# Key transposes moved from TensorE to a transposing DMA in a linear-attention and soft-tree layer

**Profile.** The page is one execution under the profiler, slowest core; times in us unless marked ns, Lnnn a source line. Parts: engine busy times, 40 slices in busy tenths (PEclk is TensorE's granted clock), DMA queues, the critical chain, the costliest instruction groups (busy, mean ns, idle before and its releaser), DMA issues.

```text
span 1271.4 us, 48688 instructions
## 1 busy us (share of the span) xinstructions
PE 1244.6 (98%) x22173; PEld 1105.0 (87%) x22173; DVE 810.3 (64%) x2186; ACT 622.4 (49%) x1007; POOL 374.3 (29%) x590
## 2 busy tenths in 40 slices
PE   5899999999999999999999999999999999999997
PEld 5789888898988989889898988989889898898986
DVE  4675766757576574765757666575765758657473
ACT  4563654536446363653636445364553636536361
POOL 3424232132421413223142321324214132231320
PEclk9899999999999999999999999999999999999999
DMA  6000001000000000001000010000000000000000
GB/s 223 19 3 19 19 2 35 3 18 20 10 28 3 19 19 10 28 3 36 2 19 19 3 35 3 19 20 10 28 3 19 19 18 20 2 19 3 19 3 18
DMA packets 21597, 25.91 MB, mean 20 GB/s; under 512 B 1025, under 2 KB 19728, under 8 KB 21392
## 3 DMA queue, kind: packets, MB, share of 16 engines
q1 hardware_dynamic: 21392, 22.82, 5.5%
HBM read 14.43 MB, written 8.39 MB: 18 GB/s over the span
## 4 chain that ended last, share of the span: by engine, by line
PE 97%; DVE 1%; ACT 1%; DMA 1%; SPq 0%; issue 0%; DVEq 0%
PE s_pair L655 25%; PE w_pair L655 20%; PE o_pair L667 9%; PE s_pair L667 9%; PE o_pair L765 6%; PE kv_pair L740 5%; PE o_pair L779 5%; PE s_pair L729 5%; PE w_pair L709 4%; PE w_pair L702 4%; PE w_pair L689 3%; DMA ffn_tok<-in_L_ffn_Wout_w_dram 1%; DVE snaps L585 0%; SPq L267 0%; PE o_pair L655 0%; ACT ex L407 0%
## 5 line engine op out<-in xcount | busy, mean ns | idle before, releaser
L329 POOL TENSOR_SCALAR_AFFINE_SELECT aT<-aT 64x512 f32<-64x512 f32 x256 | 167.6, 655 | 833.0 <-ACT aT L434 824.7
L655 PE MATMUL w_pair<-xnT,wk 128*128 128x512 f32 x768 | 205.7, 403 | 0.7 <-ACT k_tok L420 0.7
L655 PE MATMUL s_pair<-xnT,wq 128*128 128x512 f32 x756 | 194.0, 392 | 0.0
L434 ACT ACTIVATE aT<-s_pair 128x512 f32<-128x512 f32 x128 | 76.4, 597 | 238.3 <-PE s_pair L729 238.3
L585 DVE TENSOR_TENSOR snaps<-kv_pair,snaps 128x65 f32<-128x65 f32 x768 | 173.3, 226 | 26.4
L520 DVE SCALAR_TENSOR_TENSOR kT<-w_pair,bias_one,ex 128x512 f32<-128x512 f32 x128 | 96.2, 751 | 122.7 <-ACT ex L410 122.6
L655 PEld LDWEIGHTS s_pair<-xnT,wq 128*128 128x128 f32 x756 | 142.1, 188 | 31.4
L655 PE MATMUL s_pair<-wv,xnT 128*128 128x512 f32 x648 | 168.7, 395 | 0.0
L410 ACT ACTIVATE ex<-ex 128x512 f32<-128x512 f32 x256 | 161.8, 632 | 8.1
L407 ACT ACTIVATE ex<-w_pair,neg_bias 128x512 f32<-128x512 f32 x130 | 89.5, 689 | 148.5 <-PE w_pair L655 148.5
L655 PEld LDWEIGHTS w_pair<-xnT,wk 128*128 128x128 f32 x768 | 136.1, 188 | 26.6 <-ACT k_tok L420 1.0
(11 more groups left out here) (105 smaller groups left out, 1953.7 us busy)
## 6 DMA issues: line engine op xcount, KB each, us to landing
x_in<-in_L_attn_x_dram SPq DMA_DIRECT2D x16, 512.0 KB, 3.9
out_dram<-y_buf SPq DMA_DIRECT2D x32, 256.0 KB, 2.1
stage<-in_L_attn_Wv_dram SPq DMA_DIRECT2D x2, 512.0 KB, 8.0
stage<-in_L_attn_Wk_dram SPq DMA_DIRECT2D x2, 512.0 KB, 9.6
stage<-in_L_attn_Wq_dram SPq DMA_DIRECT2D x2, 512.0 KB, 10.8
stage<-in_L_attn_Wo_dram SPq DMA_DIRECT2D x2, 512.0 KB, 9.1
bv_all<-in_L_attn_bv_dram SPq DMA_DIRECT2D x1, 512.0 KB, 8.6
ffn_tok<-in_L_ffn_Wq_dram SPq DMA_DIRECT2D x1, 256.0 KB
```

Source lines behind the costliest of these rows:

```text
L329: pool.affine_select(out=part, in_=part, compare_op=ALU.is_ge, fill=0.0, base=0, pattern=[[0, 2 * CH], [1, D]], channel_multiplier=-1).the ...
L434: act.activation(aT[:, n % 2].rearrange("p h c q -> p h (c q)"), s_pair[:, :, 0:CH * D], ACT.Copy).then_inc(s_copied, 1)
L655: last = pe.matmul(dst, l, r, start=i == 0, stop=i == len(steps) - 1)
```

**Timings so far.**

- median of 3 runs: 1275.3 us (1274.66 to 1280.37)
- profiled execution: 1273.15 us, span 1271.4 us
- PE busy: 1244.6 us (98%)
- PE weight loads busy: 1105.0 us (87%)
- DVE busy: 810.3 us (64%)
- ACT busy: 622.4 us (49%)
- POOL busy: 374.3 us (29%)
- chain that ended last: PE 97%, DVE 1%, ACT 1%, DMA 1%
- mean granted TensorE clock: 0.997
- DMA, mean over the span: 20 GB/s

**Reference program.**

```python
# x: (4, 2048, 256) f32; 16 heads of 64; phi(z) = elu(z) + 1
xn = layernorm(x)
Q = phi(xn @ Wq + bq); K = phi(xn @ Wk + bk); V = xn @ Wv + bv     # (4, 2048, 16, 64)
for each token i in order:                                         # causal linear attention
    KV += outer(K[i], V[i]);  Ks += K[i]
    out[i] = (Q[i] @ KV) / (Q[i] . Ks + 1e-6)
attn = out @ Wo + bo
gate = sigmoid((xn @ tree_Wq.T) @ routers.T)                       # 255 nodes, depth 8
leaf = product of gate or 1 - gate along each path                 # 256 leaves
tree = (leaf @ leaf_values) @ Wout_w.T + Wout_b
result = x + attn + tree
```

**Change tried.** The keys of units 2 to 127 no longer pass through TensorE and PSUM to get their tokens on partitions. GpSimd splits the f32 keys into two planes of 16-bit halves (`take_apart`), SyncE issues one transposing DMA from SBUF to SBUF for both planes (`turn_keys`), and VectorE interleaves the halves again into `k_tok` (`put_together`), behind `norm` of the stretch and ahead of its next keys. ScalarE's copy of the keys goes too. Keys are now projected three units ahead instead of two, and first in each stretch; the queries stay two ahead. The planes and their transposed form have one buffer each. On TensorE, the waits for the masked scores and for the whole keys are asked for ahead of the last pass of a fill.

```diff
     n = g * PAIRS + p
-    ahead = divmod(n + 2, PAIRS) if n + 2 < blocks * PAIRS else None
+    keys = divmod(n + 3, PAIRS) if n + 3 < blocks * PAIRS else None
+    queries = divmod(n + 2, PAIRS) if n + 2 < blocks * PAIRS else None
     more = g + 1 < blocks
...
-    fills = [(name, W1) for name in head]
-    if ahead:
-        fills += [(("K", ahead[1], ahead[0]), W0), (("Q", ahead[1], ahead[0]), S0)]
+    fills = [(("K", keys[1], keys[0]), W0)] if keys else []
+    fills += [(name, W1) for name in head]
+    if queries:
+        fills.append((("Q", queries[1], queries[0]), S0))
     fills += [(name, S1) for name in tail]
+    fills.append((("oT", p, g), W1))
     if p == PAIRS - 1:
-        fills += [(("oT", p, g), W1), (("y", 0, g), O1)]
-    if ahead:
-        fills.append((("kT", ahead[1], ahead[0]), W0))
-    fills.append((("y", 1, g), S1) if p == PAIRS - 1 else (("oT", p, g), W1))
+        fills += [(("y", 0, g), O1), (("y", 1, g), S1)]
     return fills
...
          (("gate", 0, 0), S0), (("gate", 1, 0), S1), (("kT", 0, 0), W0), (("K", 1, 0), W0), (("Q", 1, 0), W1),
-         (("kT", 1, 0), W0)]
+         (("kT", 1, 0), W0), (("K", 2, 0), W0)]
...
         k_tok = sb("k_tok", [P, CH, P])
+        k_planes = sb("k_planes", [P, 2, TOK], U16)
+        k_turned = sb("k_turned", [P, 2 * CH, P], U16)
         aT = sb("aT", [P, 2, 2, CH, D])
...
         kv_filled = sem("kv_filled")
+        k_apart = sem("k_apart")
+        k_turned_in = sem("k_turned_in")
+        k_whole = sem("k_whole")
         sum_ready = sem("sum_ready")
...
-            for g in range(BLOCKS):
-                if g + 2 < BLOCKS:
-                    sp.wait_ge(x_consumed, g + 1)
-                    sp.dma_start(x_in[:, g % 2], x_rows[g + 2]).then_inc(x_loaded[g % 2], 16)
+            def turn_keys(m):
+                sp.wait_ge(k_apart, m - 1)
+                if m > 2:
+                    sp.wait_ge(k_whole, m - 2)
+                sp.dma_start_transpose(k_turned[:, :, :], k_planes[:, :, :].rearrange("p s t -> p (s t)"))\
+                  .then_inc(k_turned_in, 16)
+            def store(g):
                 for i in range(2):
...
+            turn_keys(2)
+            for n in range(UNITS):
+                g, p = divmod(n, PAIRS)
+                if p == 0 and g:
+                    store(g - 1)
+                if n + 3 < UNITS:
+                    turn_keys(n + 3)
+                if p == 2 and g + 2 < BLOCKS:
+                    sp.wait_ge(x_consumed, g + 1)
+                    sp.dma_start(x_in[:, g % 2], x_rows[g + 2]).then_inc(x_loaded[g % 2], 16)
+            store(BLOCKS - 1)
             sp.wait_ge(y_stored, 32 * BLOCKS)
...
+            def take_apart(m):
+                g, p = divmod(m, PAIRS)
+                pool.wait_ge(drained[bank_of["K", p, g]], count_of["K", p, g])
+                if m > 2:
+                    pool.wait_ge(k_turned_in, 16 * (m - 2))
+                pool.tensor_copy(k_planes[:, :, :], kT[:, m % 2].bitcast(U16).rearrange("p (t s) -> p s t", s=2))\
+                    .then_inc(k_apart, 1)
+                pool.wait_ge(k_apart, m - 1)
...
             pool.wait_ge(leaf_step, 1)
+            take_apart(2)
             for n in range(UNITS):
...
                     mask(n + 1)
+                if n + 3 < UNITS:
+                    take_apart(n + 3)
                 if p == 1:
...
                 act.wait_ge(filled[bank_of[name]], count_of[name])
-                act.activation(k_tok[:, :, :].rearrange("p c n -> p (c n)"), psum_of(name), ACT.Copy)\
+                act.activation(k_tok[:, :, :].rearrange("p c f -> p (c f)"), psum_of(name), ACT.Copy)\
                    .then_inc(drained[bank_of[name]], 1)
...
             copy_keys(("kT", 1, 0))
+            exponential(("K", 2, 0))
...
                         high_of_output(name)
-                    elif kind == "kT":
-                        copy_keys(name)
                     elif kind == "xT":
...
             def phi(name):
-                kind, p, _ = name
-                slot, dst = (0, kT) if kind == "K" else (1, qT)
+                kind, p, b = name
+                slot, dst = (0, kT[:, p % 2]) if kind == "K" else (1, qT[:, p % 2])
                 col = p + (PAIRS if kind == "K" else 0)
                 dve.wait_ge(exp_ready, exp_count[name])
-                dve.scalar_tensor_tensor(out=dst[:, p % 2], in0=psum_of(name), scalar=bias_one[:, col:col + 1],
+                dve.scalar_tensor_tensor(out=dst, in0=psum_of(name), scalar=bias_one[:, col:col + 1],
                                          in1=ex[:, slot], op0=ALU.add, op1=ALU.max)\
+            def put_together(m):
+                dve.wait_ge(k_turned_in, 16 * (m - 1))
+                dve.wait_ge(kv_filled, m)
+                dve.tensor_copy(k_tok[:, :, :].rearrange("p c f -> p (c f)").bitcast(U16)
+                               .rearrange("p (n s) -> p s n", s=2),
+                               k_turned[:, :, :].rearrange("p (s c) f -> p s (c f)", s=2)).then_inc(k_whole, 1)
...
             phi(("Q", 1, 0))
+            phi(("K", 2, 0))
...
                 norm(n)
+                if n + 2 < UNITS:
+                    put_together(n + 2)
                 if p == 0 and g + 1 < BLOCKS:
...
-            def split_product(dst, lhs, rhs, tiles):
+            def split_product(dst, lhs, rhs, tiles, at_last=None):
                 steps = [s for t in range(tiles) for s in passes(lambda a, t=t: lhs(a, t), lambda a, t=t: rhs(a, t))]
                 for i, (l, r) in enumerate(steps):
+                    if at_last and i == len(steps) - 1:
+                        at_last()
                     last = pe.matmul(dst, l, r, start=i == 0, stop=i == len(steps) - 1)
...
-            def fill(name):
+            def fill(name, at_last=None):
...
                     last = split_product(dst, lambda a, t: wt[:, a, t, i * P:(i + 1) * P],
-                                         lambda a, t: xnT[:, g % 2, a, t], KT_)
+                                         lambda a, t: xnT[:, g % 2, a, t], KT_, at_last)
                 elif kind in ("V0", "V1"):
                     last = split_product(dst, lambda a, t: xnT[:, g % 2, a, t, i * P:(i + 1) * P],
-                                         lambda a, t: wv[:, a, t, half * n:(half + 1) * n], KT_)
+                                         lambda a, t: wv[:, a, t, half * n:(half + 1) * n], KT_, at_last)
                 elif kind in ("xT", "leaf"):
...
                     for c in range(CH):
-                        last = pe.transpose(dst[:, c * P:(c + 1) * P], kT[:, i % 2, c * P:(c + 1) * P], ident[:, :])
+                        last = pe.transpose(dst[:, c * P:(c + 1) * P], kT[:, i, c * P:(c + 1) * P], ident[:, :])
                 elif kind == "oT":
                     for c in range(CH):
-                        if c == 1 and g * PAIRS + i + 1 < UNITS:
-                            until(a_masked, 2 * (g * PAIRS + i) + 4)
...
                 g, p = divmod(n, PAIRS)
-                until_drained(("kT", p, g))
+                if n < 2:
+                    until_drained(("kT", p, g))
+                else:
+                    until(k_whole, n - 1)
                 if p in (0, HALF):
...
             fill(("kT", 1, 0))
+            fill(("K", 2, 0))
             until(split_lo_pool, len(LO_POOL))
...
-                first_by_vector = fills[0][0][0] in ("V1", "xT", "leaf")
+                first_by_vector = any(bank == W1 and name[0] in ("V1", "xT", "leaf") for name, bank in fills)
+                def masked():
+                    if n + 1 < UNITS:
+                        until(a_masked, 2 * n + 4)
+                def whole():
+                    if n + 2 < UNITS:
+                        until(k_whole, n + 1)
...
                             until_drained(("leaf", t, g))
-                    if kind == "kT":
-                        until_drained(("K", i, g))
-                    fill(name)
+                    fill(name, masked if kind == "Q" else whole if bank == S1 and kind != "y" else None)
+                    if kind == "y" and i == 0:
+                        whole()
+                masked()
+                whole()
```

More of the change, by code:

```diff
@@ L9 @@
 F32R = mybir.dt.float32r
+U16 = mybir.dt.uint16
 P = 128
@@ L183, in attention_and_tree_layer @@
         tree_cols = [xn[:, 0:2].rearrange("p c n -> p (c n)"), xn[:, 2:4].rearrange("p c n -> p (c n)"),
-                     k_tok[:, :, :].rearrange("p c n -> p (c n)")]
+                     k_tok[:, :, :].rearrange("p c f -> p (c f)")]
         leafvT, woutT, routersT = [t.rearrange("p (t n) -> p t n", t=2) for t in tree_cols]
```

**Forecast.** TensorE sets the time; 126 transposes (75.6 us) off it give a 1200 us ceiling, but VectorE's added work limits the gain to 3.2 us a block, some 50 us over 16 blocks: 1222 us, range 1197 to 1400.

**Outcome.** Faster: a run takes 3.5% less time than it did.

| | before | after |
|---|---|---|
| median | 1277.36 us (4 runs) | 1232.57 us (1230.82 to 1234.09, 4 runs) |
| ratio to before | | 0.9649 (95% interval 0.9625 to 0.9673): faster |
| span of the profiled execution | 1271.4 us | 1230.5 us |
| PE busy | 1244.6 us | 1199.7 us |
| DVE busy | 810.3 us | 881.6 us |

The kernel became 3.5% faster, 44.8 us by these medians. TensorE is still what sets the time: its share of the chain that ended last went from 97% to 95%, and it is busy for 98% of the span.

What follows compares the result with a forecast made beforehand.

Steps and rivals of the forecast that it cites:

- The ceiling: On TensorE, 126 key transposes at 0.60 us each, 75.6 us, all on the path; removing them would at best give 1200 us.
- VectorE's limit: In a short stretch, VectorE's 6.1 us of work plus 1.1 to 1.4 needs 7.2 to 7.5 us against TensorE's 7.14.
- five short stretches and three longer ones: Per block, the five short stretches gain perhaps 0.2 to 0.5 us and the three longer ones 0.6.
- 3.2 us a block: The gain summed over a block's stretches, taken as some 50 us over 16 blocks, giving 1222 us.
- The transfer: Transposing DMA of the split keys, taken as 3 us from plain stores of 2.1 us and loads of 3.9 us.
- The window that it left for it: From the split's end near 5.3 us into a stretch to the interleave's request at about 9.2: 3.9 us for the DMA.
- The ring: Split, transfer, interleave and next feature map, with VectorE in order behind the interleave: transfer time D plus 3.5 us a stretch.
- The way to the slower side: Transposing DMA lands late: at D = 6 us short stretches grow from 7.74 to 9.5 us, kernel about 1400 us; slower 0.40.
- only reorders matmuls: On TensorE, moving the keys first in each stretch was claimed only to change matmul order, with no cost added.

**Why the prediction was right in direction and size, and what in it was wrong.**

The forecast was 1222 us with a range from 1197 to 1400; the kernel takes 1232.57 us. The main cause of the gain is that 126 key transposes left TensorE, which has no idle time in which they could have hidden. With the transposes alone taken out, and nothing put in their place, the kernel before went from 1274.96 to 1223.85 us (ratio 0.9606, interval 0.9589 to 0.9622). The whole change reached 0.9649 (0.9625 to 0.9673), so about nine tenths of the gain that was there arrived.

**The ceiling was mis-sized.** The forecast took the transposes' listed busy time, 76.8 us for the 128 fills or 0.60 us each, as time on the path, and put the ceiling at 1200 us. Removing them gave 51.1 us, about 0.41 us each. The next fill of a PSUM bank on TensorE starts 0.43 us behind the first key transpose, while the last one is still draining; that start-to-start distance is the price.

**VectorE's limit did not appear.** The forecast gave VectorE 1.1 to 1.4 us more in each stretch, so that it and no longer TensorE would set the short stretches and the gain would end 22 us under its ceiling. The interleave took 0.76 us. A short stretch of the changed kernel is 7.39 us long on TensorE, and VectorE still idles in it, as its timeline shows (in brackets: idle before, and what ended it):

```profile
602.51 0.76 DVE L564 COPY k_tok<-k_turned 128x1024 uint16<-128x1024 uint16 x1 [0.19 <-DMA k_turned<-k_planes]
603.21 0.75 DVE L556 SCALAR_TENSOR_TENSOR kT<-w_pair,bias_one,ex 128x512 f32<-128x512 f32 x1
603.87 0.68 DVE L548 TENSOR_TENSOR leafT<-w_pair,leafT 128x512 fp32r<-128x512 f32 x1
605.04 0.75 DVE L556 SCALAR_TENSOR_TENSOR qT<-s_pair,bias_one,ex 128x512 f32<-128x512 f32 x1 [0.48 <-ACT ex L447]
```

With split, transfer and interleave left out the changed kernel took 1226.49 us (ratio 0.9620), so the whole detour costs 4 to 6 us, where VectorE's limit was to cost 22. The two wrong terms, a ceiling 24 us too low in time (1200 against 1224 us) and a loss under it of 22 us where 9 were measured, partly cancelled, and 11 us of error were left. That the forecast is this close is in part luck.

**Two slips in the sum** changed little. It counted five short stretches and three longer ones in a block; the changed kernel has four of 7.4 us, three of 8.3 to 8.4 and the last, which writes the block's output, of 19.4. And its 3.2 us a block make 51 us over 16 blocks, which is 1224 us and not 1222.

**The transfer was sized well at its median, and the margin behind a slow one is thin.** The forecast took 3 us with no row for a transposing DMA; the median from issue to landing is 3.1 us, but 31 of the 126 took more than 4 us. The window that it left for it, 3.9 us, was about right too: in the stretch above the DMA was issued at 597.77 us, VectorE was free for the interleave some 4.6 us later and still waited 0.19 us, because this transfer took 4.7 us. SyncE's row for it and for the one of the next stretch:

```profile
597.77 1.23 SPq L296 DMA_TRANSPOSE k_turned<-k_planes  x1
```

```profile
605.15 1.23 SPq L296 DMA_TRANSPOSE k_turned<-k_planes  x1
```

The interleave of the second one began at 609.78 us, again 4.6 us behind its issue. The ring of feature map, split, transfer and interleave that the forecast named as the way to a slower kernel is thus almost as long as the stretch where the transfer is a slow one: from the interleave at 602.51 to the landing of the next transfer (605.15 + 4.6) are 7.2 us, in a stretch of 7.39. With the 3.1 us of the median it would be 5.7.

**The way to the slower side was real.** With each transfer made twice the kernel took 1466.0 us, 19% more than with one, and a turn of the ring 9.84 us. The forecast had the ring at the transfer's time plus 3.5 us; with 7.3 us for two transfers it is that time plus 2.5 us, since split (1.04 us) and interleave (0.74 us) are cheaper than I had taken them.

**What is left between the kernel and its ceiling** is about 9 us between medians (1232.57 against 1223.85 us with the transposes alone taken out) and 5.5 us by the ratios to the kernel before (0.9649 against 0.9606). The forecast put the new order of the fills at nothing ("only reorders matmuls"). In the traces a block of eight stretches takes 77.03 us in the kernel before, 73.81 with the transposes alone taken out of it, and 74.09 with the new order and no detour: 0.28 us a block, 4.5 us over 16. The keys' products now follow the attention part and the queries' follow transposes, and either start costs 0.1 us, 0.06 us net in each of the four stretches whose head is a transpose. With the detour in place a block takes 74.06 us, so the detour costs nothing there. It costs 3.5 us once, in the first block, which takes 77.63 us instead of 74.08. There VectorE waits 1.4 us for a transfer, TensorE 1.7 us for the values that VectorE makes behind it, and another 1.5 us for a mask from GpSimd. With the keys put second again, behind the first fill of each stretch, the kernel took 1230.33 us (ratio 0.9644): most blocks then take 73.8 us, but VectorE waits 25.2 us for the transfer instead of 3.6 and some blocks lose up to 1.3 us, and the two can't be told apart in the time.

**What to carry to other kernels.**

Price work on a saturated TensorE from the start of its first matmul to the start of what follows, not by the busy time listed for its group; four 128x128 f32 transposes were listed with 0.60 us and were worth 0.41. Before moving data through another path, add up the ring that an in-order engine closes with it, and compare it with the stretch, with a slow transfer and not only with the median one: here 7.2 us (5.7 by the median) against 7.39 us, and one more transfer in it, some 3.6 us, turned a gain of 3.5% into a loss of 15%. A wait for a late transfer hurts through everything that stands behind it on the waiting engine.

**What the runs showed of the hardware.**

A copy of 1024 halfwords per partition on VectorE, both tensors in SBUF, took 758 ns, while 512 f32 elements of a two-tensor operation with a source in PSUM take 691 ns. That is 0.74 ns an element against 1.35, although the halfwords are written with a stride of two. The Trainium skill, "VectorE: DVE Perf Modes", section "What auto-detection actually checks", has a mode of two elements a cycle for operations with a single source, source and destination both in SBUF and their outermost dimensions even; the interleave meets that, and the trace agrees with it.

A copy of the same size on GpSimd, with the halfwords read with a stride of two, took 1041 ns, no more than its plain operation with one source on 1024 f32 elements in the kernel before (1.05 us in its timeline).

A transposing DMA of fixed size took between 3.1 and 5.0 us from issue to landing, 4.6 and 4.7 us in the two short stretches shown. What makes it longer there was not tried.
